# One edge tile in 32 is fetched row by row from two hardware queues instead of being gathered by GpSimd

## The chip, the cores and the metric

The kernel runs on one core of a Trainium2 chip. The metric is the device time of one execution in microseconds; smaller is better. The engines work side by side, each through its own list of instructions in order, and meet at semaphores: TensorE (PE), VectorE (DVE), ScalarE (ACT), GpSimd (POOL) and SyncE (SP), which only issues DMAs.

## The reference

A graph of 6250 nodes with 256 features and 106,250 edges, sorted by destination, goes through a normalisation, an encoder of two matrix products, and two graph attention layers; then comes a slice-attention block. Both blocks are added to their input. The part that matters here is the layer:

```python
def _gat_layer(h, W, attn_l, attn_r, bias, src, dst):
    feat = (h @ W.T).reshape(-1, H, HID)
    el = jnp.einsum('nhd,hd->nh', feat, attn_l)
    er = jnp.einsum('nhd,hd->nh', feat, attn_r)
    e = jax.nn.leaky_relu(el[src] + er[dst], NEG_SLOPE)
    m = jax.ops.segment_max(e, dst, num_segments=N)
    ...
    ex = jnp.exp(e - m[dst])
    den = jax.ops.segment_sum(ex, dst, num_segments=N)
    a = ex / jnp.maximum(den[dst], 1e-09)
    out = jax.ops.segment_sum(a[:, :, None] * feat[src], dst, num_segments=N)
```

For each edge the row of its source node is needed: 256 features and 4 + 4 attention terms, 264 numbers of 4 bytes, 1056 bytes. The source nodes stand in no order.

## The kernel before, in words

The stages follow each other: constants, encoder, edges of layer 1, edges of layer 2, slice block. Function `edges` is called once a layer. The 106,250 edges are padded to 832 tiles of 128, and 32 tiles make a batch: 26 batches a layer. All loops over batches run in pairs, because the buffers `rows[0]` and `rows[1]` hold the rows of an even and an odd batch.

For a batch the engines do this:

- GpSimd (lines 825 to 833) issues 32 indirect DMAs, one a tile. Each fetches 128 rows of the table by the node numbers in one column of `idx_now` and puts them in `rows[q][:, s, :]`. Every fourth waits until VectorE has scaled the tiles two batches back that lay in the same place (line 831).
- SyncE (lines 784 to 788) loads two small tables of the batch, `er_now` and `dst_i`, once VectorE is done with those of two batches before.
- VectorE runs through 16 pairs of tiles. For each it makes a 0/1 window (1026), multiplies the rows by the attention weights (1030, `scaled`) and corrects the first column of a result (1040). Between these it prepares the weights of the next batch: maxima, exponentials' sums, inverses.
- TensorE makes two products a tile (1272) into one of four PSUM banks (`RING`). It waits until ScalarE has emptied the bank of four tiles before (1268).
- ScalarE copies the products into the accumulator `c.acc` at the columns of the tile's nodes (1167). It waits for the product and for its own copy before (1165, 1166), and loads the column numbers by eights into registers (1162). In slot 12 of a batch it reads the attention terms of the next batch out of the gathered rows (1143, waiting at 1142 until all 32 gathers have landed); in slots 19 and 29 it does further steps of the next batch's preparation. TensorE turns what line 1143 reads (1223), VectorE goes on from there.

So the next batch has to be gathered by slot 12 of the present one. At a layer's start nothing overlaps: SyncE passes line 807 when the attention terms of the destination nodes are spread out, loads the tables of batches 0 and 1, and ScalarE's first action is the read of batch 0. A last part of the change touches the slice block: `x2_out` is a row of semaphores, one for each of the 14 slots of `xm`, counted up when a slot has been stored.

Of the kernel before, what the change touches and what calls it, by code (L numbers as in the profile page):

```python
# [6 lines left out]
ACT = mybir.ActivationFunctionType  # L7
# [3 lines left out]
I32 = mybir.dt.int32  # L11
DVE_ONLY = (mybir.EngineType.DVE,)
ACT_ONLY = (mybir.EngineType.Activation,)

P = 128
N, E, D = 6250, 106250, 256
# [5 lines left out]
TPB = 32  # L22
# [13 lines left out]
RING = 4  # L36
SH, SD, SG = 8, 64, 64
INNER = SH * SD


class Core:
# [627 lines left out]
def edges(c, layer):  # L669
# [8 lines left out]
    with ExitStack() as ctx:  # L678
# [36 lines left out]
        er_at = room[:, 0:EPP * HEADS].rearrange("p (a h) -> p a h", h=HEADS)  # L715
        spread = room[:, EPP * HEADS:2 * EPP * HEADS].rearrange("p (h a) -> p h a", h=HEADS)
        first_row = sb("first_row", [P, ROW])
        p_part = [ctx.enter_context(nc.psum_tensor(f"p_part{i}_{layer}", [P, 512], F32)) for i in range(RING)]
        p_e = ctx.enter_context(nc.psum_tensor(f"p_e_{layer}", [P, 512], F32))
        p_carry = ctx.enter_context(nc.psum_tensor(f"p_carry_{layer}", [P, 512], F32))  # L720
# [10 lines left out]
                                                "mm_done", "copied", "fixed", "cleared")))  # L731
        moved, row_in, scanned = sems(nc, ctx, *(f"{n}_{layer}" for n in ("er_moved", "row_in", "scanned")))
        gathered = sems(nc, ctx, *(f"gathered{i}_{layer}" for i in range(2)))
        loaded = sems(nc, ctx, *(f"batch_in{i}_{layer}" for i in range(2)))

        HELD_FE = 6
# [38 lines left out]
            return (q * DUOS + p) % DUOS_HELD  # L775

        HELD = 2 * DUOS_HELD

        with nc.Block() as block:
            @block.sync  # L780
            def _(sp):
                def load(b, q):
                    if not known_below(b, 2):
                        sp.wait_ge(prep_by_dve, by_dve(b - 2, "e0"))
                    ee = d[f"er_edge{layer}"]
                    sp.dma_start(er[q][:], ee.rearrange("h (b t e) -> b t h e", t=TPB, e=P)[bass.ds(b, 1)].rearrange(
                        "b t h e -> (b t) h e")).then_inc(loaded[q], 16)
                    sp.dma_start(dst_i[q][:], d["dst_over"][bass.ds(b * TPB, TPB), :].unsqueeze(1).broadcast_to(
                        [TPB, HEADS, P + 2])).then_inc(loaded[q], 16)

                sp.dma_start(er_at, d[f"er_start{layer}"].rearrange("(p a) h -> p a h", p=P)).then_inc(moved, 16)
                if layer == 1:
                    with nc.allow_non_contiguous_dma(reason="short vectors"):
                        for i in range(2):
                            sp.dma_start(c.gat_b[:, i, :], d[f"b{i + 1}"].rearrange("(k p) -> p k", p=P)).then_inc(bias_in, 16)
                else:
                    with nc.allow_non_contiguous_dma(reason="short vectors"):
                        for t, n in ((wxT, d["W_xT"].rearrange("(h c) n -> c h n", c=SD)), (wsl, d["W_slice"]),
                                     (bx[:], d["b_x"].rearrange("(h c) -> c h", c=SD)),
                                     (bsl[:], bcast_rows(d["b_slice"], P, SG)),  # L800
                                     (temp[:], bcast_rows(d["temperature"], P, SH)),
                                     (c.b_out[:], bcast_rows(d["b_out"], P, D))):
                            sp.dma_start(t, n).then_inc(slices_in, 16)
                for h in range(HEADS):
                    sp.wait_ge(scanned, h + 1)
                    sp.dma_start(d[f"er_edge{layer}"][h].rearrange("(p a) -> p a", p=P), spread[:, h, :]).then_inc(moved, 16)
                sp.wait_ge(moved, 16 * (1 + HEADS))
                load(0, 0)
                load(1, 1)
                with sp.Fori(1, PAIRS) as k:  # L810
                    load(2 * k, 0)
                    load(2 * k + 1, 1)
                if layer == 1:
                    for j in range(NT):
                        sp.wait_ge(fe_ready, j + 1)
                        sp.dma_start(d["table2"][j * P:(j + 1) * P, :], fe[j % HELD_FE][:]).then_inc(stored[j % HELD_FE], 16)
                    for r in range(HELD_FE):
                        sp.wait_ge(stored[r], 16 * len(range(r, NT, HELD_FE)))

            @block.gpsimd  # L820
            def _(pool):
# [3 lines left out]
                with pool.Fori(0, PAIRS) as k:  # L825
                    for q in range(2):
                        b = 2 * k + q
                        pool.wait_ge(idx_ready, b + 1)
                        for s in range(TPB):
                            if s % 4 == 0:  # L830
                                pool.wait_ge(scaled_ready, b * DUOS + s // 2 + 2)
                            pool.nop(nofuse=True)
                            nc.gpsimd.indirect_dma_start(  # L833
                                out=rows[q][:, s, :], out_offset=None, in_=d[f"table{layer}"],
# [15 lines left out]
            def _(dve):  # L850
# [198 lines left out]
                def batch(b, q, ahead, more=False):  # L1049
                    steps = prep(b + 1, 1 - q) if ahead else {}  # L1050
                    if more:
                        dve.wait_ge(gathered[q], (b + 2 - q) * 8 * TPB)
                        index(b + 2, q)
                    for p in range(DUOS):
                        k = b * DUOS + p
# [73 lines left out]
            def _(act):  # L1129
# [8 lines left out]
                    i.then_inc(h_ready, 1)  # L1138

                def prep(b, q):  # L1140
                    def pick():
                        act.wait_ge(gathered[q], (b + 2 - q) * 8 * TPB)
                        A(el[:].rearrange("p (t h) -> p t h", h=HEADS), rows[q][:, :, D:D + HEADS],  # L1143
                          ACT.Copy).then_inc(prep_by_act, 1)

# [9 lines left out]
                    return {12: pick, 19: probs, 29: copy_fades}  # L1155

                def batch(b, q, ahead):
                    steps = prep(b + 1, 1 - q) if ahead else {}
                    for s in range(TPB):
                        i = b * TPB + s  # L1160
# [8 lines left out]
                          ACT.Copy).then_inc(copied, 1)  # L1169
                        if s in steps:  # L1170
                            steps[s]()
                        if layer == 1 and not ahead:
                            for m in RECTIFIED_AT.get(s, ()):
                                rectify(m)

                act.sem_inc(copied, RING)
                act.wait_ge(cleared, 5 if layer == 1 else 4)
                for _, step in sorted(prep(0, 0).items()):
                    step()
                with act.Fori(0, PAIRS - 1) as k:  # L1180
                    batch(2 * k, 0, True)
                    batch(2 * k + 1, 1, True)
                batch(NB - 2, 0, True)
                batch(NB - 1, 1, False)
                if layer == 1:
# [116 lines left out]
def slice_sums(c, swT, std, tables, p_sum, bank):  # L1302
# [9 lines left out]
    with ExitStack() as ctx:  # L1312
# [19 lines left out]
        p_h, p_xT, p_l, p_t = bank  # L1332

        x_in = sems(nc, ctx, *(f"jx_in{i}" for i in range(4)))
        x2_out = sems(nc, ctx, *(f"x2_out{i}" for i in range(XM)))
        (h_ready, h_turned, x2_ready, stat, var_ready, std_ready, rstd_ready, x2_turned, x2T_ready, l_done, logit_ready,
         top_ready, low_ready, ex_ready, total_ready, inv_ready, scale_ready, sw_ready, sum_done, sw_turned, swT_ready) = sems(
            nc, ctx, "h2_ready", "h2_turned", "x2_ready", "stat", "jvar_ready", "jstd_ready", "rstd_ready", "x2_turned",
# [18 lines left out]
        with nc.Block() as block:  # L1357
            @block.sync
            def _(sp):
# [5 lines left out]

                def store(j):
                    sp.wait_ge(x2_ready, j + 1)
                    sp.dma_start(d["x2"][j * P:(j + 1) * P, :], xm[:, j % XM, 0:D]).then_inc(x2_out[j % XM], 16)

                for j in range(4):  # L1370
                    load(j)
                for j in range(NT):
# [6 lines left out]
                for r in range(XM):  # L1379
                    sp.wait_ge(x2_out[r], 16 * len(range(r, NT, XM)))  # L1380

            @block.vector
            def _(dve):
                V = nc.vector

                def add(j):
                    dve.wait_ge(x_in[j % 4], 16 * (j // 4 + 1))
                    dve.wait_ge(h_turned, j + 1)
                    if j >= XM:
                        dve.wait_ge(x2_out[j % XM], 16 * (j // XM))  # L1390
                        dve.wait_ge(sum_done, j - XM + 1)
                    V.tensor_tensor(xm[:, j % XM, 0:D], p_h[:, 0:D], x[j % 4][:], ALU.add).then_inc(x2_ready, 1)
                    dve.wait_ge(x2_ready, j + 1)
# [586 lines left out]
```

## Time and profile before

| | us |
|---|---|
| median of 3 runs (lowest, highest) | 3110.59 (3104.02, 3110.99) |
| profiled execution | 3106.86 |
| its span | 3105.1 |
| GpSimd busy | 1871.3 (60%) |
| VectorE busy | 2171.8 (70%) |
| TensorE busy | 2207.3 (71%) |
| ScalarE busy | 1033.2 (33%) |

The busy times are means over five stages. The edge stages are the two long stretches in which GpSimd is at seven tenths; SyncE is not in the table, since issuing DMAs and setting registers are not counted as busy, for any engine. What an in-order queue spends on them shows only as idle time of its engine, or by the single line.

### The profile page before, as it was taken

The numbers are of one execution on the slowest core, as the hardware profiler recorded it, in microseconds if no ns is written. First come the engines' busy times: TensorE is split into PE (matmuls) and PEld (weight loads), VectorE is DVE, ScalarE is ACT, GpSimd is POOL, SyncE is SP. The second block draws the span as 40 slices with busy tenths as digits, with TensorE's granted clock in tenths as the row PEclk, the third lists the DMA queues.
The fourth block names the chain that finished last, engine by engine and source line by source line (L and its number), as shares of the span: only waits on it lengthen the run. The fifth ranks groups of instructions, "written<-read, shape, count | busy, mean of one in ns | idle before, by whom it ended". The sixth has DMA issues, their size and how long they took to land. (4 is left out here: it accounts for less than half of the span.)

```text
span 3105.1 us, 59314 instructions
## 1 busy us (share of the span) xinstructions
PE 2207.3 (71%) x10986; PEld 1807.4 (58%) x10986; DVE 2171.8 (70%) x8187; ACT 1033.2 (33%) x2720; POOL 1871.3 (60%) x1979
## 2 busy tenths in 40 slices
PE   4999993466666666666683466666666666679999
PEld 2666662355566666556572456565655565556668
DVE  4777774577777777777772677777777777787742
ACT  1555551233333333333330233333333333344420
POOL 0222224777777777777746777777777777614433
PEclk8999996677777777777785677777778877789989
DMA  5111113444444444444424444444444444311204
GB/s 132 41 44 46 45 45 101 112 112 112 112 112 112 112 112 112 112 110 112 111 66 142 112 112 112 112 112 112 112 112 112 112 112 112 94 52 60 69 28 141
DMA packets 169348, 303.37 MB, mean 98 GB/s; under 512 B 46195, under 2 KB 111989, under 8 KB 168614
## 3 DMA queue, kind: packets, MB, share of 16 engines
q0 software_dynamic: 84864, 228.80, 27.6%
q1 hardware_dynamic: 79414, 71.24, 7.6%
q10 hardware_dynamic: 4848, 1.29, 0.3%
q14 instruction: 194, 1.59, 0.2%
q8 instruction: 28, 0.46, 0.1%
HBM read 268.08 MB, written 33.08 MB: 97 GB/s over the span
## 5 line engine op out<-in xcount | busy, mean ns | idle before, releaser
L833 POOL DMA_INDIRECT rows<-table,idx_now x1664 | 1581.3, 950 | 506.9 <-issue 475.8
L1272 PE MATMUL p_part<-window,scaled 128*128 128x128 f32 x6656 | 1249.3, 353 | 214.7 <-DVE scaled L1030 133.1
L1272 PEld LDWEIGHTS p_part<-window,scaled 128*128 128x128 f32 x6656 | 1119.3, 256 | 305.5 <-ACT acc L1167 163.3
L1167 ACT ACTIVATE acc<-p_part 128x254 f32 x1664 | 638.4, 384 | 1221.7 <-PE p_part L1272 1134.5
L1030 DVE TENSOR_TENSOR scaled<-rows,p_w 128x512 f32<-128x512 f32 x832 | 564.9, 679 | 55.2 <-ACT fades L1153 53.0
L1040 DVE SCALAR_TENSOR_TENSOR acc<-acc,fades,p_part 128x1 f32 x3328 | 553.9, 207 | 32.0 <-ACT acc L1167 26.0
L1026 DVE TENSOR_TENSOR window<-p_w,rel 128x256 f32<-128x256 f32 x832 | 348.4, 419 | 121.6 <-PE p_part L1272 69.1
L434 POOL DMA_INDIRECT er_start<-fe,start_i x49 | 49.3, 1006 | 311.1 <-DVE fe L519 311.1
L1223 PE MATMUL p_e<-ident,el 128*128 128x128 f32 x52 | 20.7, 397 | 302.0 <-ACT el L1143 302.0
L917 DVE TENSOR_TENSOR e<-p_e,er_now 128x128 f32<-128x128 f32 x52 | 15.2, 291 | 258.5 <-PE p_e L1223 258.5
L1223 PEld LDWEIGHTS p_e<-ident,el 128*128 128x128 f32 x52 | 8.7, 167 | 312.0 <-issue 312.0
L608 PE MATMUL p_z<-w1a,xnT 128*128 128x512 f32 x392 | 187.6, 601 | 0.5 <-ACT xnT L554 0.5
L625 PE MATMUL p_fe<-fused,yT 128*128 128x264 f32 x784 | 184.0, 388 | 2.6 <-ACT yT L569 2.6
L569 ACT ACTIVATE yT<-p_zT,ln_b,ln_g 128x128 f32<-128x128 f32 x392 | 147.8, 466 | 52.4 <-PE p_zT L617 52.4
L625 PEld LDWEIGHTS p_fe<-fused,yT 128*128 128x128 f32 x784 | 146.1, 191 | 25.9 <-ACT yT L569 2.8
L1451 POOL TENSOR_TENSOR low<-logit,top 128x512 f32<-128x512 f32 x49 | 51.1, 1044 | 166.9 <-DVE top L1413 166.9
L1143 ACT ACTIVATE el<-rows 128x128 f32<-128x128 f32 x52 | 16.1, 309 | 330.0 <-DMA rows<-table,idx_now 330.0
L1252 PE MATMUL p_w<-ident,weight 128*128 128x128 f32 x52 | 19.5, 374 | 135.9 <-DVE weight L1013 135.9
L608 PEld LDWEIGHTS p_z<-w1a,xnT 128*128 128x128 f32 x392 | 71.5, 193 | 67.3 <-issue 65.0
L426 POOL DMA_INDIRECT rows<-in_dst,tile_i x49 | 47.1, 962 | 84.0 <-DVE tile_i L470 70.0
L1539 PE MATMUL p_sum<-xm,sw 128*128 128x258 f32 (+1 forms) x392 | 94.3, 384 | 3.7 <-POOL sw L1443 3.6
L485 DVE BATCH_NORM_STATS2 st<-p_z 128x6 f32<-128x512 f32 x49 | 34.2, 699 | 86.6 <-PE p_z L609 86.6
(291 smaller groups left out, 2540.6 us busy)
## 6 DMA issues: line engine op xcount, KB each, us to landing
rows<-table,idx_now POOLq DMA_INDIRECT x1664
table<-fe SPq DMA_DIRECT2D x49, 132.0 KB, 1.8
table<-fe_next SPq DMA_DIRECT2D x49, 132.0 KB, 1.8
x_rows<-xm SPq DMA_DIRECT2D x49, 128.0 KB, 1.7
x<-x_rows SPq DMA_DIRECT2D x49, 128.0 KB, 2.2
x<-in_x SPq DMA_DIRECT2D x48, 128.0 KB, 2.1
jx<-in_x SPq DMA_DIRECT2D x48, 128.0 KB, 2.2
out<-y SPq DMA_DIRECT2D x48, 128.0 KB, 1.7
```

What stands on the lines that cost most here:

```text
L434: nc.gpsimd.indirect_dma_start(out=d["er_start1"], out_offset=bass.IndirectOffsetOnAxis(ap=start_i[q][0:n, :], axis=0), in_=fe[q][0:n, D + ...
L569: a = A(yT[q][:, k * P:(k + 1) * P], p_zT[:, h, i * P:(i + 1) * P], ACT.Relu, bias=c.ln_b[:, k:k + 1], scale=c.ln_g[:, k:k + 1])
L608: M(p_z[q][:, h, :], xnT[q][:, k * P:(k + 1) * P], c.w1a[:, k, cols], start=k == 0, stop=False)
L625: m = M(p_fe[:, 0:ROW], yT[q][:, k * P:(k + 1) * P], c.fused[:, k, :], start=k == 0, stop=k == 7)
L833: nc.gpsimd.indirect_dma_start(out=rows[q][:, s, :], out_offset=None, in_=d[f"table{layer}"], in_offset=bass.IndirectOffsetOnAxis(ap=idx_n ...
L1026: V.tensor_tensor(window[:, slot(q, p)], iota[by].unsqueeze(1).broadcast_to([P, 2, P]), c.rel[:, bass.ds(2 * k, 2)].unsqueeze(2).broadcast ...
L1030: V.tensor_tensor(scaled[:, slot(q, p)].rearrange("p u (h f) -> p u h f", h=HEADS), rows[q][:, 2 * p:2 * p + 2, 0:D].rearrange("p u (h f) ...
L1040: o = V.scalar_tensor_tensor(out=col, in0=col, scalar=fades[q][:, a, s:s + 1], in1=p_part[s % RING][:, a * P:a * P + 1], op0=ALU.mult, op1 ...
L1167: A(c.acc[:, :, bass.ds(at[s % 8] + 1, P - 1)], p_part[s % RING][:, 0:2 * P].rearrange("p (a n) -> p a n", a=2)[:, :, 1:P], ACT.Copy).then ...
L1272: m = M(p_part[s % RING][:, a * P:(a + 1) * P], scaled[:, at, s % 2, a * P:(a + 1) * P], window[:, at, s % 2, :], start=True, stop=True)
L1451: nc.gpsimd.tensor_tensor(low[q][:], logit[q][:], wide(top[q][:]), ALU.subtract).then_inc(low_ready, 1)
L1539: m = M(p_sum[s][:, 0:D + 2], sw[q][0:n, s * P:(s + 1) * P], xm[0:n, j % XM, :], start=j == 0, stop=j == NT - 1)
```

## The change

Tile 0 of every batch is no longer gathered: GpSimd skips `s == 0` (its wait stays), and those who waited for 32 gathers wait for 31. In its place the 128 node numbers of the tile are loaded to one partition (`own_src`), read into registers by eights, and each row is fetched by a DMA of its own from the table to one partition of `own_rows`: rows 0 to 55 issued by SyncE, rows 56 to 127 by ScalarE. ScalarE issues its 72 between its copies, two or three a slot, two batches ahead; those of batches 0 and 1 stand in front of everything else it does in the layer. SyncE issues its 56 after the batch's two loads, then waits until ScalarE has read its numbers too and asks for those of two batches on. In slot 11 ScalarE waits for the 128 rows and copies them into `rows[q][:, 0, :]` (`place`).

```diff
+OWN_BY_SP = 56
+OWN_BY_ACT = P - OWN_BY_SP
...
+        own_rows = two("own_rows", [P, ROW])
+        own_src = two("own_src", [1, P], I32)
...
+        BY_POOL = TPB - 1
+
+        def own_numbers(b, q, o, engines):
+            return nc.values_load_multi_w_load_instructions(
+                own_src[q][0:1, o:o + 8], engines=engines, min_val=0, max_val=N - 1,
+                skip_runtime_bounds_check_because="a node's number")[1]
+
+        def own_row(eng, q, r, node):
+
+            eng.dma_start(own_rows[q][r:r + 1, :], d[f"table{layer}"][bass.ds(node, 1), :]).then_inc(own_in[q], 16)
...
+                def name_own(b, q):
+                    sp.dma_start(own_src[q][:], d["src"][bass.ds(TPB * b, 1), :]).then_inc(own_named[q], 16)
+
+                def load_own(b, q, more=True):
+                    sp.wait_ge(own_named[q], (b + 2 - q) * 8)
+                    if not known_below(b, 2):
+                        sp.nop(nofuse=True)
+                        sp.wait_ge(own_placed, b - 1)
+                    sp.nop(nofuse=True)
+                    for r in range(OWN_BY_SP):
+                        if r % 8 == 0:
+                            nodes = own_numbers(b, q, r, SP_ONLY)
+                        own_row(sp, q, r, nodes[r % 8])
+                    if more:
+                        sp.wait_ge(own_read, b + 1)
+                        sp.nop(nofuse=True)
+                        name_own(b + 2, q)
...
+                            if s == 0:
+                                continue
                             pool.nop(nofuse=True)
                             nc.gpsimd.indirect_dma_start(
...
+                    def place():
+                        act.wait_ge(own_in[q], (b + 2 - q) * 8 * P)
+                        act.wait_ge(scaled_ready, b * DUOS + 1)
+                        A(rows[q][:, 0, :], own_rows[q][:], ACT.Copy).then_inc(own_placed, 1)
...
-                        act.wait_ge(gathered[q], (b + 2 - q) * 8 * TPB)
+                        act.wait_ge(gathered[q], (b + 2 - q) * 8 * BY_POOL)
+                        act.wait_ge(own_placed, b + 1)
...
+                OWN_AT = {s: [] for s in range(TPB)}
+                for r in range(OWN_BY_ACT):
+                    OWN_AT[r * TPB // OWN_BY_ACT].append(r)
...
+                        for r in OWN_AT[s] if more else ():
+                            if r == 0:
+                                act.wait_ge(own_named[q], (b + 4 - q) * 8)
+                                act.wait_ge(own_placed, b + 1)
+                                act.nop(nofuse=True)
+                            if r % 8 == 0:
+                                nodes = own_numbers(b + 2, q, OWN_BY_SP + r, ACT_ONLY)
+                            own_row(act, q, OWN_BY_SP + r, nodes[r % 8])
+                            if r == OWN_BY_ACT - 1:
+                                act.sem_inc(own_read, 1)
...
+                for q in range(2):
+                    act.wait_ge(own_named[q], 16)
+                    act.nop(nofuse=True)
+                    for r in range(OWN_BY_ACT):
+                        if r % 8 == 0:
+                            nodes = own_numbers(q, q, OWN_BY_SP + r, ACT_ONLY)
+                        own_row(act, q, OWN_BY_SP + r, nodes[r % 8])
+                    act.sem_inc(own_read, 1)
...
-        x2_out = sems(nc, ctx, *(f"x2_out{i}" for i in range(XM)))
+        x2_out = sems(nc, ctx, *(f"x2_out{i}" for i in range(GROUP)))
...
-                        dve.wait_ge(x2_out[j % XM], 16 * (j // XM))
+                        dve.wait_ge(x2_out[j % GROUP], 16 * (j // GROUP))
```

The order of ScalarE at the top of its loop over two batches, before. `ISA` and `REGISTER_ALU` set registers, the activations are the copies of line 1167:

```order
L1180 ISA
L1162 TENSOR_LOAD base
L1165 REGISTER_ALU
L1166 REGISTER_ALU
L1167 ISA
L1167 ACTIVATE acc<-p_part_1 128x2x127
L1165 REGISTER_ALU
L1166 REGISTER_ALU
L1167 ISA
L1167 ACTIVATE acc<-p_part_1 128x2x127
```

The same place now (line 1225 is what 1167 was; L790 loads eight row numbers, L796 is one row):

```order
L1225 ACTIVATE acc<-p_part_1 128x2x127
L1232 ISA
L1233 REGISTER_ALU
L790 TENSOR_LOAD own_src_1
L796 ISA
L796 DMA own_rows_1<-table 1x264
L796 ISA
L796 DMA own_rows_1<-table 1x264
L796 ISA
L796 DMA own_rows_1<-table 1x264
L1223 REGISTER_ALU
L1224 REGISTER_ALU
```

Between two copies there now stand two or three pairs of an address computation and a DMA, and one load of numbers for every eight rows. The loop has 288 instructions before and 608 now.

SyncE's loop over two batches before, in full but for its ends; the first two DMAs are the tables of the even batch, the others those of the odd one:

```order
L786 ISA
L786 DMA er_now_1<-er_edge 128x1x128
L788 ISA
L788 DMA dst_i_1<-in_dst_seq 128x1x130
L784 ISA
L786 ISA
L786 DMA er_now_1<-er_edge 128x1x128
L788 ISA
L788 DMA dst_i_1<-in_dst_seq 128x1x130
```

The same place now (L806 and L808 are the tables, the number behind a name tells the even batch):

```order
L806 ISA
L806 DMA er_now0_1<-er_edge1 128x1x128
L808 ISA
L808 DMA dst_i0_1<-in_dst_seq 128x1x130
L832 ISA
L835 REGISTER_ALU
L790 TENSOR_LOAD own_src0_1
L796 ISA
L796 DMA own_rows0_1<-table1 1x264
L796 ISA
L796 DMA own_rows0_1<-table1 1x264
```

Behind the two tables of a batch 56 rows are now issued, and the tables of the next batch stand behind them.

## Rows read from the trace of the kernel before

**Rows 1.** waits of GpSimd, 594:1515 us: waiter, releaser, total, times, longest

```profile
POOL rows L833 <- issue: 209.9, 689, 0.3
```

**Rows 2.** GpSimd in order of time: start, duration (us), instruction, idle before

```profile
801.17 0.95 POOL L833 DMA_INDIRECT rows<-table,idx_now  x1 [0.30 <-issue]
802.43 0.94 POOL L833 DMA_INDIRECT rows<-table,idx_now  x1 [0.30 <-issue]
```

**Rows 3.** the reads of line 1143 in the middle of either layer

```profile
L1143 ACT ACTIVATE el<-rows x24: 309/309/310, 593.8 to 1514.9; 128x128 f32<-128x128 f32 x24
...
L1143 ACT ACTIVATE el<-rows x24: 309/309/309, 1745.9 to 2666.7; 128x128 f32<-128x128 f32 x24
```

**Rows 4.** middle of layer 1: PE, PEld, DVE, ACT, POOL busy, clock, DMA

```profile
594.00:1515.00 921.00, 613.55 (x3266) 545.82 (x3266) 701.99 (x2898) 298.36 (x829) 696.80 (x737) 0.75 0.42 112
```

**Rows 5.** the waits of ScalarE, 594 to 1515 us

```profile
ACT acc L1167 <- PE p_part L1272: 510.5, 523, 5.1
```

**Rows 6.** SyncE in order of time, the two loads of a batch

```profile
795.36 0.54 SPq L786 DMA_DIRECT2D er_now<-er_edge  x1
796.10 0.54 SPq L788 DMA_DIRECT2D dst_i<-in_dst_seq  x1
```

**Rows 7.** single lines: operation, count, min/median/max ns, first and last start

```profile
L786 SPq FUSED_REGOPS  x48: 46/47/48, 555.2 to 2627.7; - x48
L786 SPq MOVE er_now<-er_edge x48: 29/29/29, 555.3 to 2627.8; - x48
...
L1573 SPq DMA_DIRECT2D acc<-in_b_fx x1: 293/293/293, 2873.9 to 2873.9; - x1
...
L1364 SPq DMA_DIRECT2D jx<-in_x x1: 290/290/290, 2933.4 to 2933.4; - x1
...
L182 ACTq DMA_DIRECT2D attn<-in_al x8: 618/618/1282, 12.2 to 22.1; - x8
```

**Rows 8.** single lines of ScalarE's queue: register load and register arithmetic

```profile
L1162 ACTq TENSOR_LOAD <-base x208: 537/547/752, 566.9 to 2748.0; - x104
...
L1165 ACTq ALU_OP  x1536: 35/35/35, 567.7 to 2689.3; - x192
```

**Rows 9.** ScalarE in order of time, copies close behind each other

```profile
830.76 0.38 ACT L1167 ACTIVATE acc<-p_part 128x254 f32 x1 [0.18 <-ACT acc L1167]
831.32 0.38 ACT L1167 ACTIVATE acc<-p_part 128x254 f32 x1 [0.18 <-PE p_part L1272]
```

**Rows 10.** the waits of VectorE, 594 to 1515 us, at its loop's top

```profile
DVE idx_now L898 <- issue: 28.0, 10, 3.3
```

**Rows 11.** layer starts in order of time: load, read, copy

```profile
525.55 0.67 SPq L786 DMA_DIRECT2D er_now<-er_edge  x1
...
553.98 0.31 ACT L1143 ACTIVATE el<-rows 128x128 f32<-128x128 f32 x1 [65.26 <-DMA rows<-table,idx_now]
...
569.31 0.38 ACT L1167 ACTIVATE acc<-p_part 128x254 f32 x1 [2.37 <-PE p_part L1272]
...
1678.80 0.56 SPq L786 DMA_DIRECT2D er_now<-er_edge  x1
...
1706.04 0.31 ACT L1143 ACTIVATE el<-rows 128x128 f32<-128x128 f32 x1 [67.58 <-DMA rows<-table,idx_now]
```

**Rows 12.** DMA issues: count, KB each, median us to landing

```profile
x_rows<-xm SPq DMA_DIRECT2D x49, 128.0 KB, 1.7
x<-x_rows SPq DMA_DIRECT2D x49, 128.0 KB, 2.2
```

**Rows 13.** DMA queues: packets, MB, share of 16 engines

```profile
q0 software_dynamic: 84864, 228.80, 27.6%
q1 hardware_dynamic: 79414, 71.24, 7.6%
```

**Rows 14.** SyncE in order of time: a load at the start, one alone

```profile
4.35 1.08 SPq L148 DMA_DIRECT2D gext<-in_W2T  x1
...
87.85 0.34 SPq L394 DMA_DIRECT2D x<-in_x  x1
```

More of the change, by code:

```diff
@@ L13 @@
 ACT_ONLY = (mybir.EngineType.Activation,)
+SP_ONLY = (mybir.EngineType.SP,)
 P = 128
@@ L733, in edges @@
         gathered = sems(nc, ctx, *(f"gathered{i}_{layer}" for i in range(2)))
+        own_named, own_in = (sems(nc, ctx, *(f"{n}{i}_{layer}" for i in range(2))) for n in ("own_named", "own_in"))
+        own_read, own_placed = sems(nc, ctx, f"own_read_{layer}", f"own_placed_{layer}")
         loaded = sems(nc, ctx, *(f"batch_in{i}_{layer}" for i in range(2)))
@@ L807, in _ @@
                 sp.wait_ge(moved, 16 * (1 + HEADS))
+                def name_own(b, q):
[12 more added lines that the diff above has]
+                        sp.wait_ge(own_read, b + 1)
+                        sp.nop(nofuse=True)
+                        name_own(b + 2, q)
+                name_own(0, 0)
+                name_own(1, 1)
                 load(0, 0)
                 load(1, 1)
-                with sp.Fori(1, PAIRS) as k:
-                    load(2 * k, 0)
-                    load(2 * k + 1, 1)
+                load_own(0, 0)
+                load_own(1, 1)
+                with sp.Fori(1, PAIRS - 1) as k:
+                    for q in range(2):
+                        load(2 * k + q, q)
+                        load_own(2 * k + q, q)
+                for q in range(2):
+                    load(NB - 2 + q, q)
+                    load_own(NB - 2 + q, q, more=False)
                 if layer == 1:
@@ L1051, in batch @@
                     if more:
-                        dve.wait_ge(gathered[q], (b + 2 - q) * 8 * TPB)
+                        dve.wait_ge(gathered[q], (b + 2 - q) * 8 * BY_POOL)
                         index(b + 2, q)
@@ L1154, in copy_fades, with batch @@
                           ACT.Copy).then_inc(prep_by_act, 1)
-                    return {12: pick, 19: probs, 29: copy_fades}
-                def batch(b, q, ahead):
+                    return {11: place, 12: pick, 19: probs, 29: copy_fades}
+                OWN_AT = {s: [] for s in range(TPB)}
+                for r in range(OWN_BY_ACT):
+                    OWN_AT[r * TPB // OWN_BY_ACT].append(r)
+                def batch(b, q, ahead, more=False):
                     steps = prep(b + 1, 1 - q) if ahead else {}
@@ L1176, in _ @@
                 act.sem_inc(copied, RING)
+                for q in range(2):
+                    act.wait_ge(own_named[q], 16)
[5 more added lines that the diff above has]
+                    act.sem_inc(own_read, 1)
                 act.wait_ge(cleared, 5 if layer == 1 else 4)
@@ L1180, in _ @@
                 with act.Fori(0, PAIRS - 1) as k:
-                    batch(2 * k, 0, True)
-                    batch(2 * k + 1, 1, True)
+                    batch(2 * k, 0, True, more=True)
+                    batch(2 * k + 1, 1, True, more=True)
                 batch(NB - 2, 0, True)
@@ L1367, in store @@
                     sp.wait_ge(x2_ready, j + 1)
-                    sp.dma_start(d["x2"][j * P:(j + 1) * P, :], xm[:, j % XM, 0:D]).then_inc(x2_out[j % XM], 16)
+                    sp.dma_start(d["x2"][j * P:(j + 1) * P, :], xm[:, j % XM, 0:D]).then_inc(x2_out[j % GROUP], 16)
                 for j in range(4):
@@ L1378, in _ @@
                         tables.load(sp, d)
-                for r in range(XM):
-                    sp.wait_ge(x2_out[r], 16 * len(range(r, NT, XM)))
+                for r in range(GROUP):
+                    sp.wait_ge(x2_out[r], 16 * len(range(r, NT, GROUP)))
             @block.vector
```

## The prediction

> **What bounds the kernel now.** I read the waits of each engine inside the edge stage first, then the order of time around one wait, then the busy table of the stage, and last the prices of single instructions by line.
>
> The edge stages hold two layers of 26 batches. GpSimd's largest wait there is for its own issue, 0.3 us at a time [rows 1], and its gathers stand 1.25 us apart, of which 0.95 is busy [rows 2]. A batch has 32, so 32 x 1.25 = 40.0 us. ScalarE reads the gathered tile once a batch (line 1143), and in either layer those 24 reads lie (1514.9 - 593.8) / 23 = 40.05 us apart [rows 3]: the period is GpSimd's. ScalarE is busy a third of that stretch and VectorE three quarters [rows 4]; ScalarE's largest wait is for TensorE's products, 510.5 us of 921 [rows 5]. So ScalarE looks idle, but it works in order: what is put between two of its copies is paid in its own queue before the next copy, and TensorE has four result banks to run ahead.
>
> **The change part by part.**
>
> GpSimd loses one gather of 32: its period falls to 31 x 1.25 = 38.8 us. If it stayed the bound, that would be 1.25 us a batch.
>
> Each of the 128 rows becomes a DMA of its own, with its address from a register. Its price on a queue: on SyncE the two loads of a batch are such DMAs, the second starting 796.10 - 795.36 = 0.74 us after the first, which took 0.54 [rows 6]. The 0.20 between them holds the address arithmetic (0.046) and a register move (0.029) with the gaps [rows 7]. The DMA itself took 0.54 there for 128 pieces in a three-level pattern. The one transfer of the trace that is a single row (line 1573, 512 numbers to one partition) took 0.293, and a 106-row one 0.290; ScalarE's own small transfers at the start took 0.618 [rows 7]. A row here costs at least 0.293 + 0.046 + 0.029 = 0.37 us, at most 0.618 + 0.20 = 0.82. I take 0.293 + 0.20 = 0.49, since the single-row transfer has the same form. I assume that ScalarE's queue issues as fast as SyncE's, which no row proves.
>
> A load of eight numbers into registers (TENSOR_LOAD) takes 0.547 on ScalarE [rows 8]; with gaps 0.60.
>
> ScalarE, for one batch: 72 rows x 0.493 = 35.5 us. Nine loads of row numbers and the four of today: 13 x 0.60 = 7.8. The 32 copies: two close behind each other stand 0.56 apart, 0.38 of it the copy [rows 9]. A copy runs beside the DMAs issued behind it, so I count only the 0.18 between copies, 0.035 of register arithmetic [rows 8] and a gap of 0.02: 32 x 0.235 = 7.5. The five other activations (the new copy of 264 numbers among them, which run beside the DMAs too) and the new waits I estimate at 0.9, some 0.1 each for the queue and 0.4 for the waits. Together 51.7 us, well over GpSimd's 38.8.
>
> The loop of ScalarE over two batches grows from 288 to 608 instructions. VectorE's has 652, and at its top VectorE stood up to 3.3 us with nothing to wait for, 28.0 us in ten of the passes of the stretch [rows 10]; ScalarE, with 288, has no such wait among its own. I add 28.0 / 23 = 1.2 us a batch: 52.9. The Trainium skill, Advanced Engine Details and Errata, section ISA Cache, says that such an engine keeps two lines of 256 instructions; by that 608 no longer fit and 288 do, and the row of VectorE agrees. Without this term the sum below would be 55 us less.
>
> What waits behind ScalarE: each copy frees a result bank for TensorE (line 1267) and a column for VectorE (line 1037). Both then run at ScalarE's pace, and GpSimd too, since it refills a tile only after VectorE has scaled it. The period becomes 52.9 us, 12.9 more.
>
> SyncE, for one batch: 56 x 0.493 + 7 x 0.60 + 1.5 for the two loads of today + 0.5 to fetch the numbers = 33.8 us. It works a batch ahead and waits for ScalarE at its end, so it is under the 52.9 and hides. Uncovered, it would be felt only with ScalarE under 33.8.
>
> Start of a layer: ScalarE now issues the rows of two batches before its first read. The numbers are asked for at 525.55, when SyncE is through line 807 [rows 11]; with 0.3 to issue and about 2 to land (another load from memory lands in 2.2 [rows 12]), then 144 x 0.493 + 18 x 0.60 = 81.8, and 0.7 for the new copy, the first read comes at 610.4 instead of 553.98: +56.4. The first product is copied 15.3 later, as before, and 12 slots of 1.62 follow to the second read: 645.1 instead of 593.8, so +51 remains. The second layer begins alike (1678.80 to 1706.04, 27.2 us against 28.4 [rows 11]): 1 more.
>
> End of a layer: the last two batches issue no rows on ScalarE. The last read follows after 20 slots of 1.62 and 12 at about 1.25, 47 us instead of 41: +6.
>
> Sum of a layer: 51 + 23 x 12.9 + 6 = 354. Two layers and the 1: 709 us. The profiled execution took 3106.9 (span 3105.1 and 1.8 around it), 0.1% under the median of the runs, 3110.6. 3107 + 709 = 3816; I say 3815.
>
> Edits that I cost at nothing, up or down: the store semaphores of the last stage are seven instead of fourteen, so VectorE waits for a store seven tiles back instead of fourteen; such a store lands 1.7 us after issue [rows 12], long before. The empty instructions behind waits are a few hundredths of a us, in the 0.9 and 1.5. If either cover failed, it would be the landing time once a tile.
>
> The Trainium skill, DMA: Bandwidth & Descriptors, section Rules for kernel authors, speaks against the change: many small transfers should be made one large one, for under 64 KB one pays mostly overhead. The rows bear it out: a packet of SyncE's queue moved in 47 ns on average (7.6% of 16 x 3105 us over 79,414 packets [rows 13]), and issuing one row costs ten times that.
>
> **The rivals.**
>
> *The rows hide, and the kernel gets faster.* ScalarE waits 510.5 us for products [rows 5], room for 22 us a batch. It decides where a row costs less than (38.8 - 16.2 - 1.2) / 72 = 0.30 us, all arithmetic included. Then the period is 38.8: 23 x 1.2 = 29 us a layer won, some 19 lost at its start (+29 at the first read, 10 regained since two batches are gathered by then): 3107 - 20 = 3087. Against it: the bare transfer is 0.29, and the arithmetic is not free. In the Trainium skill, DMA: Bandwidth & Descriptors, section Issuing engines are not separate DMA queues, the issuing time is called usually small relative to the DMA; by that one would expect this rival. The rows here show the opposite order.
>
> *SyncE and ScalarE issue through something shared.* At the program's start, where both queues issue at once, a 128-row load took 1.08 us [rows 14] against 0.34 for one alone later. If each of SyncE's 56 rows held one of ScalarE's for 0.293, the period would be 52.9 + 16.4 = 69.3: 51 + 16 + 23 x 29.3 + 10 = 751 a layer, 4610. The start is also where queues fill with large transfers, so I hold a part of it likelier than all.
>
> *A cheaper row on ScalarE, but still the bound.* At 0.37 the period is 26.6 + 16.2 + 1.2 = 44.0: 30 + 23 x 4 + 2 = 124 a layer, 3355.
>
> *The landing is the bound.* If all 128 single packets pile on one of the 16 engines, which the gathers hold 42% of the time [rows 4], they need 128 x 0.047 = 6 us, or 21 at the 0.162 of GpSimd's packets (27.6% of 16 x 3105 over 84,864 [rows 13]). Both are under 52.9; it would take 0.28 us a row to decide. At 0.4: 0.42 of the period + 51 is the period, 88 us, 5400.
>
> **How the numbers follow.** Forecast, a row between 0.42 and 0.57 us: 0.79. Cheaper but still ScalarE: 0.08. Shared issue or slow landing in full: 0.08. Rows hidden: 0.05, of which 0.03 faster and 0.02 the same. The ends: at 0.42 the period is 47.6 and a layer 39 + 23 x 7.6 + 3 = 217, so 3540; at 0.57 it is 58.4 and a layer 65 + 23 x 18.4 + 8 = 496, so 4100; a little of the shared issue takes that to 4130. Range 3530 to 4130. Under 0.3% (9 us) either way counts as no change, about what a measurement of this kernel can tell. Slower: 0.95.
>
> **What would show it.** Right: the reads of line 1143 some 53 us apart; GpSimd's gathers waiting for scaled tiles; ScalarE's copies no longer waiting for products but for its own queue; a row on either queue every 0.49 us; the first read near 610 us. Wrong: reads 38.8 us apart, or ScalarE waiting for the landing of own rows, or SyncE's DMAs much longer than 0.3 us wherever ScalarE issues as well.

## The result, and the profile after

| | before | after |
|---|---|---|
| median, us (lowest, highest; 4 runs each) | 3110.79 (3104.02, 3111.34) | 3734.76 (3728.70, 3738.31) |
| ratio, 95% interval | | 1.201 [1.1985, 1.2034] |
| profiled execution, its span, us | 3106.86, 3105.1 | 3738.31, 3736.5 |

The kernel became 20% slower. The forecast was 3815 us with a range of 3530 to 4130. The sum came out 80 us high, and as the last sections show, it came that near because errors of both signs met in it.

The head of the page of the changed kernel, and two of its DMA queues (q10 is ScalarE's; q14 carries instructions):

```profile
PE 2527.5 (68%) x10986; PEld 2061.1 (55%) x10986; DVE 2269.7 (61%) x8187; ACT 1047.6 (28%) x2772; POOL 1824.3 (49%) x1927
...
q10 hardware_dynamic: 12336, 5.26, 0.8%
q14 instruction: 490, 4.01, 0.4%
```

No engine is busier than 68%, and ScalarE, which will turn out to be the bound, is the least busy of all. GpSimd went from 60% to 49%.

First the period, as in [rows 3]: ScalarE's read of the gathered rows (line 1143 before, 1197 now), first over the whole run, then from the third read of layer 1 to its last but one, then from the second of layer 2 to its last but one. The second fence is the whole run of the kernel before.

```profile
L1197 ACT ACTIVATE el<-rows x52: 300/301/310, 602.9 to 3338.2; 128x128 f32<-128x128 f32 x52
...
L1197 ACT ACTIVATE el<-rows x23: 300/301/302, 687.9 to 1829.4; 128x128 f32<-128x128 f32 x23
...
L1197 ACT ACTIVATE el<-rows x24: 300/301/301, 2104.0 to 3297.8; 128x128 f32<-128x128 f32 x24
```

```profile
L1143 ACT ACTIVATE el<-rows x52: 309/309/310, 554.0 to 2708.0; 128x128 f32<-128x128 f32 x52
```

The period is (1829.4 - 687.9) / 22 = 51.9 us in layer 1 and (3297.8 - 2104.0) / 23 = 51.9 in layer 2, against 40.05 before. The first read is 49 us late, the last one 630.2 us late, and the span is 631.4 us longer: all of the loss lies in the two edge stages.

Then the waits in the middle of layer 1 (638 to 1830 us, 23 batches), as in [rows 1, 5]: waiter, releaser, total, times, longest. GpSimd; VectorE after and (594 to 1515 us) before; ScalarE; SyncE:

```profile
POOL rows L881 <- DVE scaled L1078: 339.3, 176, 5.3
POOL rows L881 <- issue: 173.9, 527, 1.8
```

```profile
DVE acc L1088 <- ACT acc L1225: 237.3, 311, 2.4
...
DVE acc L1040 <- ACT acc L1167: 4.3, 13, 0.3
```

```profile
ACT acc L1225 <- PE p_part L1348: 484.1, 346, 4.2
ACT acc L1225 <- issue: 297.6, 223, 5.0
ACT acc L1225 <- ACT acc L1225: 105.5, 167, 1.0
```

```profile
SPq L843 <- ACTq L1239: 424.1, 22, 31.9
```

GpSimd, which before waited for little but its own issue, now waits for scaled tiles, and VectorE, which scales them, now waits for ScalarE's copies: 237.3 us against 4.3. So the two stand behind ScalarE in a row. SyncE waits for ScalarE too: without the last wait, the long one at the layer's end, (424.1 - 31.9) / 21 = 18.7 us a batch, so its own work is 51.9 - 18.7 = 33.2. ScalarE's list is the trap of this profile: it still names TensorE's products first. The same engine in order of time, with the DMAs that it issues (start, duration, instruction, idle before; `x2` is two DMAs in one stretch):

```profile
999.99 0.38 ACT L1225 ACTIVATE acc<-p_part 128x254 f32 x1 [0.95 <-issue]
1000.13 0.59 ACTq L796 DMA_DIRECT2D own_rows<-table  x2
1000.97 0.39 ACT L1225 ACTIVATE acc<-p_part 128x254 f32 x1 [0.60 <-PE p_part L1348]
1001.87 0.83 ACTq L796 DMA_DIRECT2D own_rows<-table  x2
1002.96 0.38 ACT L1225 ACTIVATE acc<-p_part 128x254 f32 x1 [1.60 <-issue]
```

The copy at 1000.97 is put down to the product. But from 1000.13 to 1000.72 the queue was issuing two rows, and their arithmetic and the copy's own register work fill the rest: the copy could not have started sooner, whenever the product came. The idle time of an engine goes to the event that came last by the profile, and a queue busy with DMAs is no event. So I added up ScalarE's queue instead, from the start of each instruction to the start of the next, over the twelve batches from 948.7 to 1571.3 us:

| us a batch | forecast | measured |
|---|---|---|
| 72 rows (DMA 20.4, address arithmetic 4.8, register moves 4.5) | 35.5 | 29.6 |
| 13 register loads (9 of row numbers 7.2, 4 of column numbers 3.1) | 7.8 | 10.3 |
| 32 copies: their register arithmetic, waits and issue | 7.5 | 8.9 |
| loop top | 1.2 | 1.4 |
| all else | 0.9 | 1.7 |
| sum | 52.9 | 51.9 |

The 27 waits for a product among the copies' entries took 88 ns each. Where the queue is fullest (E6 and E10 below) the same wait takes 55, so some 27 x 0.033 = 0.9 us of the 51.9 is waiting for products: the queue is 98% full.

### The profile page after: what moved, and what is told of

The parts are those of the page before. It is cut to its first block and busy times, and to the rows that moved or that the text cites. A ratio compares the mean times of both kernels' runs of the same rounds, so it can differ in the third digit from the quotient of the medians.

```text
span 3736.5 us, 80792 instructions
## 1 busy us (share of the span) xinstructions
PE 2527.5 (68%) x10986; PEld 2061.1 (55%) x10986; DVE 2269.7 (61%) x8187; ACT 1047.6 (28%) x2772; POOL 1824.3 (49%) x1927
## 5 line engine op out<-in xcount | busy, mean ns | idle before, releaser
L881 POOL DMA_INDIRECT rows<-table,idx_now x1612 | 1533.7, 951 | 1171.1 <-DVE scaled L1078 766.7
L1348 PE MATMUL p_part<-window,scaled 128*128 128x128 f32 x6656 | 1554.5, 408 | 456.6 <-DVE scaled L1078 372.2
L1348 PEld LDWEIGHTS p_part<-window,scaled 128*128 128x128 f32 x6656 | 1358.8, 301 | 600.5 <-issue 328.2
L1088 DVE SCALAR_TENSOR_TENSOR acc<-acc,fades,p_part 128x1 f32 x3328 | 569.0, 212 | 547.4 <-ACT acc L1225 525.1
L1607 PE MATMUL bank<-wc,x2T 128*128 128x512 f32 x196 | 93.9, 602 | 1.0 <-ACT x2T L1557 1.0
L1192 ACT ACTIVATE rows<-own_rows 128x264 f32<-128x264 f32 x52 | 21.5, 414 | 232.0 <-issue 232.0
```

The costliest lines, as they stand in the source:

```text
L881: nc.gpsimd.indirect_dma_start(out=rows[q][:, s, :], out_offset=None, in_=d[f"table{layer}"], in_offset=bass.IndirectOffsetOnAxis(ap=idx_n ...
L1088: o = V.scalar_tensor_tensor(out=col, in0=col, scalar=fades[q][:, a, s:s + 1], in1=p_part[s % RING][:, a * P:a * P + 1], op0=ALU.mult, op1 ...
L1348: m = M(p_part[s % RING][:, a * P:(a + 1) * P], scaled[:, at, s % 2, a * P:(a + 1) * P], window[:, at, s % 2, :], start=True, stop=True)
L1607: m = M(p_l[:], x2T[j % 2][:, k, :], c.wc[:, k, :], start=k == 0, stop=k == 1)
```

## The experiments

Theory: ScalarE's queue is the bound, and each row, each register load and the loop top add to it what they take of the queue. Rivals: the two queues share something when they issue; the rows land too late; SyncE is what ScalarE waits for. The kernel before, run beside them, took 3101.84 for E1 to E4, 3102.64 for E5 to E8 and 3105.83 for E9 and E10.

**E1: nobody fetches the rows.** Both loops over `own_row` and their number loads are taken out, `own_rows` is filled with zeros once.

```diff
-                            if r % 8 == 0:
-                                nodes = own_numbers(b + 2, q, OWN_BY_SP + r, ACT_ONLY)
-                            own_row(act, q, OWN_BY_SP + r, nodes[r % 8])
```

> Leaves out: tile 0 of each batch is neither gathered nor fetched, zeros take its place; all waits, the small load of row numbers and the copy of slot 11 stay. This is the most the change can win. Own-queue theory (ScalarE's queue sets the period by what it issues): reads of the gathered tile 31 x 1.25 = 38.8 us apart, GpSimd the bound again, first read near 554 us, time 3107 - 2 x 30 = about 3047. If something else in the kernel binds near 40 us (VectorE's chain), the reads stay at 39.5 to 40 and the time at 3085 to 3107.

Measured: 3036.28 us, ratio 0.9789 [0.9761, 0.9818]. The reads in the middle of layer 1, and the queue of instructions:

```profile
L1195 ACT ACTIVATE el<-rows x24: 300/309/310, 589.2 to 1481.4; 128x128 f32<-128x128 f32 x24
```

```profile
q14 instruction: 250, 2.05, 0.2%
```

The period is 892.2 / 23 = 38.8 = 31 x 1.25. This is what the missing gather is worth by itself, 2.1%, with the new copy, its waits and the store semaphores of the last stage still in. All else is the price of fetching the rows.

**E2: SyncE's 56 rows alone. E3: ScalarE's 72 rows alone.** The other queue's loop is taken out, the wait for the rows lowered to match:

```diff
-                        act.wait_ge(own_in[q], (b + 2 - q) * 8 * P)
+                        act.wait_ge(own_in[q], (b + 2 - q) * 8 * 56)
```

> Leaves out ScalarE's 72 rows (zeros instead); SyncE issues its 56. Own-queue theory: SyncE's 33 us a batch hide, reads 38.8 us apart, first read near 560, time 3050 to 3060. Landing theory (rows of one DMA engine arrive too slowly and gate slot 11): 56/128 of the load, period 38.8 as well, so no test of it. Shared-issue theory (the two queues slow each other): SyncE's DMA alone falls from 0.225 us and its register loads from 0.79 to the 0.55 seen in the kernel before.

> Leaves out SyncE's 56 rows (zeros instead); ScalarE issues its 72. Own-queue theory: period stays 50 to 52 us, time 3690 to 3735, first read near 603. Shared-issue theory: every row of SyncE that no longer collides saves 0.1 to 0.29 us, period 36 to 46, time 3150 to 3480; the 0.45 us DMAs behind a register load and the 0.79 us loads shrink. Landing theory: 72/128 of the load, period about 38.8.

Measured: E2 3040.64, ratio 0.9803 [0.9775, 0.9832]; E3 3719.55, ratio 1.1992 [1.1958, 1.2027]. The reads of the two and the rows' DMAs, of E2:

```profile
L1199 ACT ACTIVATE el<-rows x24: 300/309/309, 592.3 to 1484.8; 128x128 f32<-128x128 f32 x24
...
L796 SPq DMA_DIRECT2D own_rows<-table x2912: 224/225/306, 530.6 to 2612.2; - x195
L790 SPq TENSOR_LOAD <-own_src x364: 690/784/946, 529.5 to 2608.4; - x182
L1222 ACTq TENSOR_LOAD <-base x208: 538/548/755, 574.1 to 2683.8; - x104
```

of E3 (the first line from the second read of layer 1 to its last but two):

```profile
L1195 ACT ACTIVATE el<-rows x23: 300/301/302, 634.4 to 1772.6; 128x128 f32<-128x128 f32 x23
...
L796 ACTq DMA_DIRECT2D own_rows<-table x3744: 217/217/651, 525.7 to 3313.0; - x198
L790 ACTq TENSOR_LOAD <-own_src x468: 540/823/907, 524.8 to 3308.3; - x156
L1218 ACTq TENSOR_LOAD <-base x208: 545/759/799, 612.9 to 3362.6; - x104
```

and of the changed kernel, where both issue:

```profile
L796 ACTq DMA_DIRECT2D own_rows<-table x3744: 217/217/713, 528.6 to 3328.0; - x198
L796 SPq DMA_DIRECT2D own_rows<-table x2912: 224/225/489, 530.1 to 3286.8; - x195
L790 ACTq TENSOR_LOAD <-own_src x468: 542/821/1004, 527.6 to 3323.3; - x156
L790 SPq TENSOR_LOAD <-own_src x364: 689/784/1001, 528.9 to 3282.9; - x182
L1220 ACTq TENSOR_LOAD <-base x208: 539/759/889, 615.8 to 3378.8; - x104
```

E2's period is 38.8, the same as with no rows; E3's is 1138.2 / 22 = 51.7, the changed kernel's but for 0.2. A row's DMA takes 0.225 on SyncE and 0.217 on ScalarE, alone or together. So SyncE's part is hidden, ScalarE's is the whole loss, and two rivals fall: the shared issue, and SyncE as what ScalarE waits for. In the Trainium skill, DMA: Bandwidth & Descriptors, section Issuing engines are not separate DMA queues, two issuers are said to save just the issuing time. That they do save it agrees with the equal durations here. The rival of the landing falls with E3 as well: 72 single packets or 128, the period is the same. In the changed kernel itself the instruction in slot 11 that waits for the 128 rows starts at most 0.04 us after the end of the one before it, in all 48 batches of the loops: the rows were always there. E1 and E2 came out about 10 us below what was expected; the kernel before ran 5 us faster beside them than in its profile, the rest was not traced.

One surprise is in the last line of each fence. The load of column numbers, which the change did not touch, takes 0.548 us in E2 and 0.759 in E3: it is slower where rows are issued in the same queue, not where another queue issues them.

**E4: all 128 rows, at fixed addresses.** The DMAs stay, the number loads and the address arithmetic go (so other rows than the tile's own are fetched).

```diff
-                eng.dma_start(own_rows[q][r:r + 1, :], d[f"table{layer}"][bass.ds(node, 1), :]).then_inc(own_in[q], 16)
+                eng.dma_start(own_rows[q][r:r + 1, :], d[f"table{layer}"][node:node + 1, :]).then_inc(own_in[q], 16)
```

> The 128 DMAs stay on both queues (56 and 72), but at fixed addresses of the table: no register loads and no address arithmetic, so wrong rows. Own-queue theory: ScalarE's batch falls by 9 x 0.795 + 72 x 0.128 = 16.4 us to 35.5, GpSimd becomes the bound at 38.8, first read near 570, time 3050 to 3075. Landing theory: the same 128 packets arrive as late, period stays near 52, time near 3735.

Measured: 3095.26 (8 runs, 3087.36 to 3102.39; the profile is of the longest), ratio 0.9973 [0.9958, 0.9987]. The reads, and GpSimd's waits from 610 to 1530 us:

```profile
L1195 ACT ACTIVATE el<-rows x24: 300/301/302, 602.3 to 1527.4; 128x128 f32<-128x128 f32 x24
```

```profile
POOL rows L879 <- issue: 201.1, 645, 1.1
POOL rows L879 <- DVE scaled L1076: 48.0, 60, 3.7
```

The size is as expected: without 9 loads and 72 sets of arithmetic the loss is gone. The period is not: 925.1 / 23 = 40.2 in layer 1, and 39.4 in layer 2, where 38.8 was expected. ScalarE's queue is filled for about 35 of the 40.2 us (waits for products there take 6.5, of which 1.5 is the least such a wait costs), and yet GpSimd stands 48.0 / 23 = 2.1 us a batch in front of scaled tiles, of which its usual 0.3 at a time would make 0.8. The wait of up to 3.7 us suggests the lump at the loop's top (2.6 us here too), which four result banks don't bridge, but no run took that lump away: it is argued, not shown. By itself the lump costs nothing: in E1 and E2 ScalarE stops as long at its loop's top in layer 2 and not in layer 1 (see the last section), and both layers have a period of 38.8. What is shown is that the bound is slowed, by 1.4 and 0.6 us, where ScalarE's in-order queue is filled to 35 / 38.8 = 90% of the bound's period; why the two layers differ stays open.

**E5: 72 rows on SyncE, 56 on ScalarE. E6: 32 and 96.**

```diff
-OWN_BY_SP = 56
+OWN_BY_SP = 72
```

> SyncE 72 rows, ScalarE 56, nothing else changed. By the prices measured in the changed kernel (0.411 us a row, 0.795 a register load of eight, 15.1 for the rest) ScalarE's batch is 15.1 + 56 x 0.411 + 7 x 0.795 = 43.7 us, SyncE's 72 x 0.408 + 9 x 0.83 + 4 = 40.9, so the own-queue theory expects reads 43.7 us apart and about 3330 us. Landing theory: as many rows as in the changed kernel, period 51.9 and 3735.

> SyncE 32 rows, ScalarE 96. Own-queue theory: 15.1 + 96 x 0.411 + 12 x 0.795 = 64.1 us a batch, first read near 627, about 4380 us. Landing theory: 51.9 and 3735.

Measured: E5 3345.23, ratio 1.0782 [1.076, 1.0804]; E6 4283.91, ratio 1.3807 [1.378, 1.3835]. The reads of layer 1, of E5 and of E6:

```profile
L1197 ACT ACTIVATE el<-rows x24: 300/301/302, 615.5 to 1638.4; 128x128 f32<-128x128 f32 x24
```

```profile
L1197 ACT ACTIVATE el<-rows x24: 300/301/302, 666.1 to 2100.3; 128x128 f32<-128x128 f32 x24
```

The periods are 44.5 and 62.4; with 51.9 for 72 rows that is 0.46 and 0.44 us for each row moved to ScalarE, its share of a load of eight in it. The queue's own sums say a little more, (29.6 + 7.2) / 72 = 0.51. So the expected slope of 0.51 was too steep at either end, by 0.8 and 1.7 us of period. About half of that is in the waits: as rows come in, the 27 waits for products shrink from 105 ns (56 rows) to 88 (72) and 55 (96), 0.5 and 0.9 us a batch. Most of the rest in E6 is that a row took 0.404 of the queue there instead of 0.411, and a load 0.784 instead of 0.795. The direction and the lever are the theory's. In E5 SyncE, now with 72 rows, waits for ScalarE only 55.8 us in 20 waits, 2.8 a batch; both queues are nearly full.

**E9 and E10: ScalarE loads its 72 numbers in 3 loads of 24, or in 18 of 4.** The register loads were the term that the forecast had too low, so they are changed by themselves.

```diff
-                            if r % 8 == 0:
-                                nodes = own_numbers(b + 2, q, OWN_BY_SP + r, ACT_ONLY)
-                            own_row(act, q, OWN_BY_SP + r, nodes[r % 8])
+                            if r % ACT_LOADS == 0:
+                                nodes = own_numbers(b + 2, q, OWN_BY_SP + r, ACT_ONLY, ACT_LOADS)
+                            own_row(act, q, OWN_BY_SP + r, nodes[r % ACT_LOADS])
```

> ScalarE loads its 72 row numbers in 3 loads of 24 instead of 9 of 8; all else as in the changed kernel. Question: what does a register load cost where the queue is the bound? Theory A, a fixed part and a part per number: SyncE's loads took 0.785 us for 8 numbers and 1.233 for 16, so 0.056 a number; with the 0.795 that a load of 8 takes of ScalarE's queue, one of 24 takes about 1.7, three 5.1 instead of 7.2 us a batch. Besides, the first row behind a load takes 0.45 instead of 0.22 us, and there are six fewer of them: 1.4. Period 51.9 - 3.5 = 48.4, the reads start 7 us sooner in each layer, time about 3560. Rival B, each load costs 0.8 whatever its size: 2.4 instead of 7.2, period 45.7, about 3430. Rival C, the numbers alone count, or the queue is not the bound: 51.9, about 3735.

> The same edit the other way: 18 loads of 4 numbers. Theory A: a load of 4 takes about 0.57 of the queue, 18 take 10.3 instead of 7.2, and nine more rows stand first behind a load, 2.1: period 57.1, time about 3995. Rival B, 0.8 a load whatever its size: 14.3 and 2.1 more, period 61.2, about 4190. Rival C: 51.9, about 3735.

Measured: E9 3599.7, ratio 1.1596 [1.1577, 1.1616]; E10 3950.38, ratio 1.2724 [1.2703, 1.2745]. The loads of E9, then of E10:

```profile
L791 ACTq TENSOR_LOAD <-own_src x156: 1491/1677/1942, 525.1 to 3176.6; - x156
```

```profile
L791 ACTq TENSOR_LOAD <-own_src x936: 308/587/757, 527.9 to 3543.8; - x188
```

Theory A holds in its parts. Three loads of 24 take 5.1 us of the queue a batch (5.1 expected), 18 of 4 take 10.1 (10.3 expected), and the rows' DMAs go from 20.4 to 18.8 and 22.3, since fewer or more of them stand behind a load. Rivals B and C fall. The periods are 49.6 and 56.0 where 48.4 and 57.1 were expected: again about 1 us is given back or taken by the waits for products.

**E7: SyncE alone, and every second batch.** E2 had shown 115.6 / 21 = 5.5 us of SyncE's 38.8 unused with 56 rows, and ScalarE's share to be the loss. So SyncE fetches all 128 rows of tile 0 of the even batches from the third on, over two batches; odd batches are gathered as before, and ScalarE keeps only the copy. **E8** is the same with 16 numbers a load. Two lines of the edit, against the kernel before:

```diff
+                        if s == 0 and q == 0 and not known_below(b, 1):
+                            continue
```

> A version that should beat both: only the even batches from the third on (12 a layer) have tile 0 fetched row by row, all 128 rows by SyncE over two batches, none by ScalarE; the first pair of batches is gathered as before, and the copy of slot 11 stays for those batches. SyncE needs 128 x 0.408 + 16 x 0.83 + about 6 = 71.5 us of the two batches' 78.8, so it hides; the period alternates between 38.8 and 40.0, 39.4 on average: 2 x 23 x 0.65 = 30 us less than before, 3070 to 3080, ratio 0.988 to 0.992. If the rows arrive late for slot 11 (SyncE over 78.8 us a pair), ScalarE waits there and it is equal to before or slower.

> As the version with every second batch, but the row numbers are loaded into registers by sixteens instead of eights. If a register load costs per instruction, SyncE saves 8 x 0.8 = 6.6 us a pair; if it costs per number, about nothing. GpSimd still sets the period: time equal to the version with eights within 0.3%.

Measured: E7 3071.64 (3071.54 to 3075.75), ratio 0.9905 [0.9888, 0.9921]; E8 3069.78 (3067.75 to 3071.89), ratio 0.9895 [0.9879, 0.9912]. Reads, GpSimd's and SyncE's waits (594 to 1495 us) of E7:

```profile
L1199 ACT ACTIVATE el<-rows x24: 302/309/310, 592.0 to 1498.1; 128x128 f32<-128x128 f32 x24
```

```profile
POOL rows L874 <- issue: 204.5, 671, 0.3
...
SPq L802 <- DVE e L964: 53.8, 22, 6.8
```

and the loads of E8:

```profile
L792 SPq TENSOR_LOAD <-own_src x192: 1221/1233/1443, 555.4 to 2614.6; - x192
```

The period is 906.1 / 23 = 39.4 = 31.5 x 1.25: GpSimd is the bound again and loses half a gather a batch. This version, and E8 with it, beats both kernels, by 1% against the kernel before. SyncE has some 53.8 / 23 = 2.3 us a batch left, so little more can be moved to it. E8's cheaper loads lie on a queue that does not decide, and the two agree within 0.1%.

## Why the prediction was right, and where it was not

- *The bound before, and GpSimd's gain.* Right: 38.8 without the rows (E1).
- *ScalarE's queue becomes the bound and sets everyone's pace.* Right: E3 alone has the whole loss. That the idle-looking ScalarE has little room, in order, is what decided the sign.
- *A row at 0.49 us.* Too high: 29.6 / 72 = 0.41. The DMA was taken as the single-row transfer's 0.293 [rows 7]; a row behind another takes 0.217. The 0.20 between two loads of SyncE held other things than a row has between; here arithmetic and move take 9.2 / 72 = 0.13. This is 5.9 us a batch too much, 271 us over 46 periods. A row of 0.41 lies under the band of 0.42 to 0.57 that the range was built on: with the other terms as forecast it gives a period of 72 x 0.411 + 17.4 = 47.0 and some 3510 us, an estimate by the forecast's own sum, below the range. That the time fell inside it is partly luck, since dearer loads and slots made up for the cheaper rows.
- *A register load at 0.60.* Too low: 0.79 of the queue. The 0.547 [rows 8] was true of a queue without rows. Besides, the first row behind a load takes 0.45 (median) against 0.217; that part is inside the 0.41. 2.5 us a batch too little, 115 us.
- *Slots 7.5, all else 0.9.* Too low by 1.4 and 0.8.
- *Loop top 1.2 us a batch, read from VectorE's row.* Right in size: 2.76 us a pass, 1.4 a batch. The sum missed the period by 52.9 - 51.9 = 1.0 because these errors of 5.9 and -4.9 met; the forecast of the period was better than its terms.
- *SyncE hides at 33.8.* Right: 33.2 in the changed kernel.
- *First read at 610.4, then +51.* Measured 602.9, and the second at 637.4 instead of 645.1: 144 cheaper rows and 18 dearer loads, with the same two errors.
- *End of a layer +6.* Wrong: 1869.2 - 1829.4 = 39.8 us from the last but one read to the last, 1.2 less than before. The step that failed is the 12 slots at about 1.25 us. Copies without rows between them stood 0.7 apart there:

```profile
1866.64 0.38 ACT L1225 ACTIVATE acc<-p_part 128x254 f32 x1 [0.18 <-ACT acc L1225]
1867.21 0.38 ACT L1225 ACTIVATE acc<-p_part 128x254 f32 x1 [0.19 <-PE p_part L1348]
1867.77 0.38 ACT L1225 ACTIVATE acc<-p_part 128x254 f32 x1 [0.18 <-ACT acc L1225]
```

  GpSimd's 1.25 is no limit at that point: its last gather of the layer starts at 1858.3, before the first of these 12 slots at 1860.6.
- *The sum.* Layer 1 cost 43.6 + 23 x 11.8 - 1.2 = 313 us instead of 354: its last read is at 1869.2 instead of 1555.9. Layer 2 lost 50.3 up to its first read and 266.6 from there to its last, 317 us instead of 355. Together 630.
- *What would show it.* One sign was wrong: I wrote that the copies would no longer wait for products but for their own queue. The waits view names products for 484 us all the same, and only the order of time shows the queue.
- *The landing.* Right that it does not decide, but its threshold of 0.28 us a row was a slip: by its own terms 0.58 x 52.9 / 128 = 0.24.
- *The store semaphores at nothing.* From the last read to the end it is 3736.5 - 3338.2 = 398.3 us, and 3105.1 - 2708.0 = 397.1 before. Right within 1.2 us.

## What to carry to other kernels

An engine that computes a third of the time may have a queue that is full or nearly so: before giving it DMAs to issue, add up its queue from start to start, register work and loads included, and leave more than a tenth of the period free (E4 is the one case here of a queue filled to nine tenths). Give single-row DMAs to an engine that computes nothing, and only as many as its queue holds (E7). Where that queue decides, load their row numbers in large groups (E9; in E8 it changed nothing). A waits view that blames the producer doesn't clear the consumer: look at the consumer's queue in order of time.

## What the runs showed of the hardware that was not expected

**A register load and its neighbours.** A load of eight numbers takes 0.547 us on ScalarE without rows in the queue and 0.76 to 0.82 with them; a row's DMA takes 0.217 and directly behind a load 0.45 (612 of the 3744, by the median). The row at 1001.87 above shows it: two rows behind a load span 0.83 us, two others 0.59. On SyncE the same first row takes 0.27 against 0.225. By E8 to E10 a number costs about the same on either engine, (1.233 - 0.784) / 8 = 0.056 us on SyncE and (1.677 - 0.587) / 20 = 0.055 on ScalarE, on top of a fixed part of 0.34 to 0.37.

**The loop top.** The queue of ScalarE stands still at the end of a pass:

```profile
1236.24 0.59 ACTq L796 DMA_DIRECT2D own_rows<-table  x2
1240.63 0.38 ACT L1225 ACTIVATE acc<-p_part 128x254 f32 x1 [4.15 <-issue]
```

2.5 of these 4.15 us lie between the branch and the next instruction, the rest is a load of 0.73 and register work. How long the queue stops between the branch and the next instruction goes with the records that the trace has of one pass (register moves counted, so that ScalarE's 608 instructions are 752 records, and SyncE's 383 records are 265 without them). ScalarE with 288 (before) and SyncE with 233 (E6) stop 0.2 us. ScalarE with 446 (E4) to 902 (E6) and SyncE with 383 stop 2.3 to 3.5 us at every return to the top, and the stop does not grow with the length.

In between, the length does not decide. ScalarE's loops of 300 (E1), 302 (E2) and 292 records (E7) stop 0.2 us at every return in layer 1, and 2.4 to 3.5 us at every return in layer 2, where the same loop lies at another place of the program. The packets of instructions tell the same: from the third read of a layer to its last but one, queue q14 moves 75 packets in either layer of the kernel before, and in E1 75 in layer 1 and 130 in layer 2. The Trainium skill, Advanced Engine Details and Errata, section ISA Cache, gives two lines of 256 instructions. By that two lines hold 512, and loops of 383 and 446 records could fit; here they paid at every return, and one of 300 paid in one layer, and the measurement decides: 512 is no safe size. That the place of a loop in the program is what divides the layers is argued, not shown: no run moved a loop.

**The clock.** The middle of layer 1 by engine, as in [rows 4]:

```profile
638.00:1830.00 1192.00, 758.91 (x3267) 658.80 (x3266) 750.65 (x2898) 304.79 (x851) 675.79 (x714) 0.58 0.33 88
```

The same products took 758.9 us of TensorE instead of 613.6, at a granted clock of 0.58 against 0.75, between the levels of 1.2 and 2.4 GHz. TensorE was busy 64% of this stretch and 67% of that of before, held up by ScalarE. It is not the bound: waiting for products is some 0.9 us of the 51.9 a batch, so the slower clock cost little through them. But its busy time is no measure of its work: a quarter more of it here is the same products.
